# Two layer norms with variance, root and reciprocal taken with tokens on the partitions

**Profile.** One profiled execution on the slowest core, in us unless ns is written; L12 is line 12 of the kernel. 1 busy time (PEld: TensorE's weight loads), 2 busy tenths in 40 slices (PEclk: granted clock), 3 DMA queues, 4 the chain that ended last, 5 costly groups with the idle time before them and its releaser, 6 DMA issues. The chain is left out here.

```text
span 2133.5 us, 29280 instructions
## 1 busy us (share of the span) xinstructions
PE 1853.7 (87%) x9983; PEld 1296.8 (61%) x9984; DVE 1214.4 (57%) x2730; ACT 752.6 (35%) x1777; POOL 106.6 (5%) x98
## 2 busy tenths in 40 slices
PE   1788879899857989899769999999997987999996
PEld 1333334365516778778547666666663446999996
DVE  6677754365665767667677666666663325333332
ACT  1255520444321444344334343444332312332221
POOL 0000000000000000000000000000000000233332
PEclk7899965999875999999989999999999995999998
DMA  5000000000141411112100000000007004122222
GB/s 153 30 1 1 1 1 14 11 1 1 51 127 62 139 39 60 39 39 59 42 1 1 1 1 1 0 0 1 1 1 275 1 21 143 28 34 34 35 34 62
DMA packets 51265, 82.48 MB, mean 39 GB/s; under 512 B 4161, under 2 KB 31047, under 8 KB 50838
## 3 DMA queue, kind: packets, MB, share of 16 engines
q1 hardware_dynamic: 43154, 70.82, 10.7%
q0 software_dynamic: 7488, 10.23, 3.1%
q10 hardware_dynamic: 532, 0.25, 0.1%
HBM read 71.34 MB, written 12.04 MB: 39 GB/s over the span
## 5 line engine op out<-in xcount | busy, mean ns | idle before, releaser
L1125 PE MATMUL bank<-tail_parts 128*128 128x512 f32 x2592 | 622.8, 399 | 47.5 <-DVE tail_parts L1532 17.3
L1125 PEld LDWEIGHTS bank<-tail_parts 128*128 128x128 f32 x2592 | 487.5, 191 | 162.3 <-issue 46.2
L1116 ACT ACTIVATE tail_parts<-arena 128x512 fp32r<-128x512 f32 (+1 forms) x241 | 125.4, 554 | 177.9 <-DVE arena L1547 139.2
L2454 ACT ACTIVATE arena<-bank,arena 128x128 f32<-128x128 f32 x312 | 89.3, 369 | 207.8 <-PE bank L2427 107.0
L2427 PE MATMUL bank<-arena,tail_experts 128*128 128x128 f32 x1248 | 145.7, 275 | 0.0
L2427 PEld LDWEIGHTS bank<-arena,tail_experts 128*128 128x128 f32 x1248 | 142.5, 192 | 0.1
L1749 PE MATMUL bank<-arena 128*128 128x512 f32 x256 | 124.5, 612 | 8.6 <-DVE arena L1894 8.6
L1823 ACT ACTIVATE arena<-bank 32x128 f32<-32x128 f32 x256 | 68.8, 269 | 162.7 <-PE bank L1775 158.0
L396 PE MATMUL bank<-arena 128*64 128x384 f32 x512 | 97.9, 503 | 29.4 <-ACT arena L401 29.4
L2478 DVE COPY tail_experts<-arena 128x2048 f32 x39 | 47.9, 1228 | 107.2 <-PE bank L2427 107.2
L1809 ACT ACTIVATE arena<-bank,arena 128x512 f32<-128x512 f32 x128 | 87.9, 689 | 55.7 <-PE bank L1125 50.6
(11 more groups left out here) (324 smaller groups left out, 2660.7 us busy)
## 6 DMA issues: line engine op xcount, KB each, us to landing
arena<-router_weights SPq DMA_DIRECT2D x32, 512.0 KB, 4.9
arena<-in_L_ffn_W_dram SPq DMA_DIRECT2D x16, 512.0 KB, 8.2
arena<-in_L_ffn_W_dram SPq DMA_DIRECT2D x8, 1024.0 KB
arena<-in_L_cond_qkv_w_dram SPq DMA_DIRECT2D x1, 6144.0 KB, 23.0
arena<-in_x_dram SPq DMA_DIRECT2D x2, 1024.0 KB, 11.0
arena<-in_L_ffn_w_gate_up_dram SPq DMA_DIRECT2D x1, 2048.0 KB, 18.9
arena<-in_L_ffn_we_dram SPq DMA_DIRECT2D x1, 2048.0 KB, 10.5
tail_experts<-in_L_cond_ffn_w_dram SPq DMA_DIRECT2D x2, 1024.0 KB, 6.3
```

The source lines that it names most:

```text
L1116: return nc.scalar.activation(high, x, ACT.Copy) if by_act else nc.vector.tensor_copy(high, x)
L1125: last = nc.tensor.matmul(to, w(a, k), x(b, k), start=start and k == 0 and i == 0, stop=stop and k == chunks - 1 and i == 2)
L2454: nc.scalar.activation(to[:, a, :], of[:, a * P:(a + 1) * P], ACT.Gelu, bias=m.biasB[:, bass.ds(e * HC + (at + a), 1)]).then_inc(out, 1)
```

**Starting point.**

| | before |
|---|---|
| time, median of 3 runs | 2138.76 us (2136.54 to 2139.05) |
| the profiled execution's own time | 2135.27 us |
| its span | 2133.5 us |
| TensorE busy (PE) | 1853.7 us, 87% of the span |
| VectorE busy (DVE) | 1214.4 us, 57% |
| ScalarE busy (ACT) | 752.6 us, 35% |
| first norm, `phase_mix2`, from its first mean to its last affine step | 614.82 to 649.32 us |
| granted TensorE clock, 614 to 650 us | 0.78 |
| second norm, `phase_norm3`, from its first mean to its last shift | 1045.93 to 1085.82 us |
| granted TensorE clock, 1045 to 1086 us | 0.75 |
| centring, normalising, and each half of `modulate` (128x1024) | 1.22 us each |
| affine step of `phase_mix2` (two of 128x512) | 1.00 us |

**Reference program.**

```python
def _L2_cond_ref(inputs, ...):
    ...
    x = inputs + proj
    mu = jnp.mean(x, axis=-1, keepdims=True)
    var = jnp.mean((x - mu) ** 2, axis=-1, keepdims=True)
    out = (x - mu) / jnp.sqrt(var + EPS) * ln_gamma + ln_beta
    return out

def _L3_cond_ref(x, timestep_embed, ...):
    ...
    def _ln(x):
        mu = jnp.mean(x, axis=-1, keepdims=True)
        var = jnp.var(x, axis=-1, keepdims=True)
        return (x - mu) * jax.lax.rsqrt(var + EPS)
    ...
    x1 = _ln(x) * (1.0 + scale1) + shift1
```

**Change tried.** Both norms get a new helper. The mean stays as it was. For the variance the squares are now the stationary operand, in eight 128x128 pieces for each tile, and one column of the constant is the moving one, so that the variances of 512 tokens lie in four columns with tokens on the partitions. Root and reciprocal work on 128x4. Four products per tile, of a column repeated 128 times with the identity, spread the result over all partitions into a bank of its own. The order is new: two means are issued ahead, then on TensorE the variance of n, the mean of n+2, the spread of n, and on VectorE the reciprocal of n, the affine step of n-1, the centring of n+1, the normalising of n. There are three centred buffers in place of two, and root and reciprocal have two small buffers each.

```diff
+def layernorm_by_rows(nc, m, src, bufs, banks, finished):
+    sem = m.sem
+    s = Names()
+    (s.mean, s.centered, s.squared, s.var, s.std, s.rstd, s.normed, s.spread) = (
+        sem(f"norm_{k}") for k in (
+            "mean", "centered", "squared", "var", "std", "rstd", "normed", "spread"))
+    M, V, R = banks
+    parts = TILE // P
+    first = lambda v: v[:, 0:parts]
+    def pe_mean(eng, n):
+        wait(eng, s.centered, n)
+        for k in range(KD):
+            last = nc.tensor.matmul(M[:, :], m.mean, src(n)[:, k, :], start=k == 0, stop=k == KD - 1)
+        last.then_inc(s.mean, 1)
+    def pe_var(eng, n):
+        eng.wait_ge(s.squared, n + 1)
+        wait(eng, s.std, n)
+        for i in range(parts):
+            for k in range(KD):
+                last = nc.tensor.matmul(V[:, i:i + 1], bufs.sq[:, k, i * P:(i + 1) * P], m.mean[:, 0:1],
+                                        start=k == 0, stop=k == KD - 1)
+        last.then_inc(s.var, 1)
+    def pe_spread(eng, n):
+        eng.wait_ge(s.rstd, n + 1)
+        wait(eng, s.normed, n)
+        for i in range(parts):
+            last = nc.tensor.matmul(R[:, i * P:(i + 1) * P], bufs.rstd[n % 2][:, i:i + 1].to_broadcast([P, P]), m.ident,
+                                    start=True, stop=True)
+        last.then_inc(s.spread, 1)
+    def act(eng, n):
+        eng.wait_ge(s.centered, n + 1)
+        wait(eng, s.var, n)
+        nc.scalar.activation(bufs.sq, bufs.xc[n % 3], ACT.Square).then_inc(s.squared, 1)
+        eng.wait_ge(s.var, n + 1)
+        wait(eng, s.rstd, n - 1)
+        nc.scalar.activation(bufs.std[n % 2], first(V), ACT.Sqrt, bias=m.eps_ln).then_inc(s.std, 1)
+    def dve_center(eng, n):
+        eng.wait_ge(s.mean, n + 1)
+        finished(eng, n - 2)
+        nc.vector.tensor_tensor(bufs.xc[n % 3], src(n), M[:, :].unsqueeze(1).to_broadcast([P, KD, TILE]),
+                                ALU.subtract).then_inc(s.centered, 1)
+    def dve_rstd(eng, n):
+        eng.wait_ge(s.std, n + 1)
+        wait(eng, s.spread, n - 1)
+        nc.vector.reciprocal(bufs.rstd[n % 2], bufs.std[n % 2]).then_inc(s.rstd, 1)
+    def dve_norm(eng, n):
+        xc = bufs.xc[n % 3]
+        eng.wait_ge(s.spread, n + 1)
+        eng.wait_ge(s.squared, n + 1)
+        nc.vector.tensor_tensor(xc, xc, R[:, :].unsqueeze(1).to_broadcast([P, KD, TILE]), ALU.mult).then_inc(s.normed, 1)
+    def pe(eng, ready=None, beside=None):
+        for n in range(2):
+            if ready:
+                ready(n)
+            pe_mean(eng, n)
+        for n in range(NT):
+            pe_var(eng, n)
+            if n + 2 < NT:
+                if ready:
+                    ready(n + 2)
+                pe_mean(eng, n + 2)
+            pe_spread(eng, n)
+            if beside and n:
+                beside(n - 1)
+        if beside:
+            beside(NT - 1)
+    def dve(eng, affine):
+        dve_center(eng, 0)
+        dve_center(eng, 1)
+        for n in range(NT):
+            dve_rstd(eng, n)
+            if n:
+                eng.wait_ge(s.normed, n)
+                affine(n - 1, bufs.xc[(n - 1) % 3])
+            if 0 < n < NT - 1:
+                dve_center(eng, n + 1)
+            dve_norm(eng, n)
+        eng.wait_ge(s.normed, NT)
+        affine(NT - 1, bufs.xc[(NT - 1) % 3])
+    s.pe, s.act, s.dve = pe, act, dve
+    return s
+def row_buffers(c):
+    bufs = Names()
+    bufs.xc, bufs.sq = [c(KD, TILE) for _ in range(3)], c(KD, TILE)
+    bufs.std, bufs.rstd = ([c(TILE // P) for _ in range(2)] for _ in range(2))
+    return bufs

...
-    bufs = ln_buffers(c)
+    bufs = row_buffers(c)
     assert c.place[0] <= ADA_W
     s = Names()
     (s.sums, s.wT, s.wT_out, s.qw, s.keys, s.keys_out, s.sq, s.scores, s.rms, s.rrms, s.scored, s.max, s.shifted,
...
             "sums", "wT", "wT_out", "qw", "keys", "keys_out", "sq", "scores", "rms", "rrms", "scored",
             "max", "shifted", "exp", "total", "rtotal", "attn", "attn_bcast", "weighted", "attended",
             "proj", "added", "out"))
-    ln = layernorm(nc, m, 0, lambda n: tokens(yT, n), bufs, bank[6:8])
+    ln = layernorm_by_rows(nc, m, lambda n: tokens(yT, n), bufs, bank[5:8], lambda dve, tiles: wait(dve, s.out, tiles))
     groups = lambda v: v.rearrange("p (b n) -> p b n", n=NB2)
     spread = lambda v: v.unsqueeze(2).to_broadcast([1, B, NB2])
 
...
                     last = nc.tensor.matmul(bank[1][:, g * B:(g + 1) * B], woT[:, k, g * P:(g + 1) * P], attT[:, k, :],
                                             start=k == 0, stop=k == KD - 1)
             last.then_inc(s.proj, 1)
-            for n in range(NT + 1):
-                if n < NT:
-                    if n % 2 == 0:
-                        pe.wait_ge(s.added, n // 2 + 1)
-                    ln.pe(pe, n)
-                if n:
-                    ln.pe_var(pe, n - 1)
+            ln.pe(pe, ready=lambda n: pe.wait_ge(s.added, n // 2 + 1))
 
         @block.sync
         def _(sp):
...
                                            .to_broadcast([P, B // 2, T]), ALU.add)
                 last.then_inc(s.added, 1)
             dve.wait_ge(s.added, 2)
-            for n in range(NT + 1):
-                if n < NT:
-                    wait(dve, s.out, n - 1)
-                    ln.dve_center(dve, n)
-                if n:
-                    xn = ln.dve_norm(dve, n - 1)
-                    for k in range(KD):
-                        g, b = BIAS_A["gamma"] + k, BIAS_A["beta"] + k
-                        last = v.tensor_scalar(tokens(yT, n - 1)[:, k, :], xn[:, k, :], m.biasA[:, g:g + 1],
-                                               m.biasA[:, b:b + 1], ALU.mult, ALU.add)
-                    last.then_inc(s.out, 1)
+            def affine(n, xn):
+                for k in range(KD):
+                    g, b = BIAS_A["gamma"] + k, BIAS_A["beta"] + k
+                    last = v.tensor_scalar(tokens(yT, n)[:, k, :], xn[:, k, :], m.biasA[:, g:g + 1],
+                                           m.biasA[:, b:b + 1], ALU.mult, ALU.add)
+                last.then_inc(s.out, 1)
+
+            ln.dve(dve, affine)
 
 
 def router(nc, m, turn, logits, experts, top, c, factor, normalize, ready):
...
 
     sem, bank = m.sem, m.bank
     c = carver(m.arena, WL2)
-    bufs = ln_buffers(c)
+    bufs = row_buffers(c)
     s_mod = sem("norm3_modulated")
-    ln = layernorm(nc, m, 0, lambda n: tokens(xT, n), bufs, bank[6:8])
+    ln = layernorm_by_rows(nc, m, lambda n: tokens(xT, n), bufs, bank[5:8], lambda dve, tiles: wait(dve, s_mod, 2 * tiles))
 
     with nc.Block() as block:
         @block.sync
...
 
         @block.tensor
         def _(pe):
-            ln.pe(pe, 0)
-            for n in range(1, NT + 1):
-                if n < NT:
-                    ln.pe(pe, n)
-                ln.pe_var(pe, n - 1)
+            ln.pe(pe)
 
         @block.scalar
         def _(act):
...
 
         @block.vector
         def _(dve):
-            ln.dve_center(dve, 0)
-            for n in range(1, NT + 1):
-                if n < NT:
-                    wait(dve, s_mod, 2 * (n - 1))
-                    ln.dve_center(dve, n)
-                xn = ln.dve_norm(dve, n - 1)
-                modulate(nc, dve, m, xn, n - 1, SHIFT1, SCALE1, tokens(yT, n - 1), s_mod, 2 * n - 1)
+            def affine(n, xn):
+                modulate(nc, dve, m, xn, n, SHIFT1, SCALE1, tokens(yT, n), s_mod, 2 * n + 1)
+
+            ln.dve(dve, affine)
             dve.wait_ge(s_mod, 2 * NT)
 
 
```

**After the run.** The kernel needs nearly the same time, 0.31% more.

The changed kernel takes 2144.64 us (median of 7 runs, 2142.82 to 2148.63), the kernel before beside it 2139.0 us (2136.34 to 2141.12). The ratio is 1.0031 with a 95% interval of 1.0019 to 1.0043: slower, with medians 5.6 us apart. This ratio and those of the experiments are each to runs of the kernel before on the same chip. The profiled execution took 2146.37 us and its span is 2144.6 us, 11.1 us over the span of before.

What follows compares the result with a forecast made beforehand. VectorE was taken to bound the norms; the new ring would end them 8 us earlier at the higher clock or 6.6 us later at the lower. Expecting mostly the lower, a net loss of about 2.5 us gave 2141 us, between 2134 and 2148.

Steps and rivals of the forecast that it cites:

- VectorE bounds the norms of before: In both norms VectorE sets the pace, 6.82 us from one reciprocal to the next, while TensorE waits.
- 26.8 us of reciprocals: In the two norms, VectorE time of eight of twelve wide reciprocals, replaced by four-column divisions that cost almost nothing.
- a ring through four engines: In both norms, each tile's steps wait on one another in turn: 7.5 us at the higher clock, 11.9 at the lower.
- The prices: Step times in the norms' ring, such as a mean of 1.88 us at the higher clock and 3.6 at the lower.
- The first end: Both norms together end 8 us earlier if the clock stays up.
- The second: Both norms together end 6.6 us later if the clock is low from the fourth mean on.
- One-column products: In the norms, these and idle spells of 3 to 4 us a tile were expected to bring the lower clock.
- a net loss of about 2.5 us: Expected for the norms, with the lower clock for most of the second half.
- the right side: The forecast of 2141 us was slower than before; slower by more than 0.2% had chance 0.36, faster 0.18.
- the outcome given the best chance: Whole kernel: a time within 0.2% of the kernel before, chance 0.46.
- The clock decides: In the norms, TensorE's clock level settles gain or loss; if it stays up through both, the kernel takes 2131 us.

Runs made afterwards that it cites:

- Two edits: The new form in the first norm alone, ratio 1.0022, and in the second norm alone, ratio 1.0041, each against the kernel before.
- one more profile: The kernel before with only the second norm put into the new form: 2146.86 us, ratio 1.0041.

**Why the prediction held the time and was wrong in where it goes.**

The main cause of the outcome: the two norms end earlier, not later, and attention behind them runs longer because TensorE's granted clock falls more often at its idle spells, seven times in place of four. In the two profiles the norms together gained 2.0 us (34.5 to 35.2 and 39.9 to 37.2), and attention went from 527.0 to 534.3 us with TensorE busy 500.6 in place of 492.5 us on the same records. That it is the start that counts, and not the new code, is shown by waiting: 2.5 us of VectorE work ahead of attention brought the changed kernel from 2144.64 down to 2141.12 us and its attention to 530.0 us, and, with extra products that nothing waits for keeping TensorE busy in the norms, from 2140.56 to 2134.51 us (ratios to the kernel before of 1.0009, at least 0.9999, and 0.998, at most 0.9994). The first of these two pairs has intervals that overlap (at least 1.0019 and at most 1.0024); a price of the new code would have put the delayed kernel at 1.0031 or more.

- *VectorE bounds the norms of before, and 26.8 us of reciprocals go.* Right: VectorE's busy time in the two norms fell from 29.2 and 32.7 us to 16.1 and 19.6 us.
- *The new order is a ring through four engines, 7.5 us a tile at the higher clock and 11.9 us at the lower.* Right as a mechanism. One turn in the trace of the changed kernel took 9.71 us, with the mean at the lower clock and the variance at the higher; with extra products that keep TensorE busy it took 7.20 us. Of the 26.8 us the norms kept 2.0; those products brought 6.0 more, which the lower clock had cost, and the rest went into the ring, in which VectorE now waits. The prices held too, though the 3.6 us for a mean at the lower clock came from a row of a variance of the same shape: means there took 3.75 to 3.78 us.
- *Both norms end 8 us earlier if the clock stays up, 6.6 us later if it is low from the fourth mean on.* The first end agrees: with the extra products, and a clock that was up for most of the norms, they took 32.2 and 34.2 us, 8.0 us less than before. The second was leaned on too far: the fourth mean was at the lower clock, but the variance of the third tile ran at the higher one again in each norm (1.84 us), only the last was at the lower (3.57 us), and the norms ended 2.0 us earlier. One-column products were thus not enough to keep the clock low.
- *So a net loss of about 2.5 us, in the norms.* This is the step that failed. The sum of the norms was 4.5 us too high, and the rest of the kernel was taken as unchanged, which it was not: +7.2 us in attention and +4.6 us behind it in the profiles. The predicted 2141 us had the right side for the wrong reason: the measured 2144.64 us came from a term that wasn't in the sum. That it lies in the range of 2134 to 2148 us is luck as far as the mechanism goes, and the outcome given the best chance, a time within 0.2%, did not come.
- *The clock decides.* Right, but the place where it decided most is attention, behind the norms, where an equal idle spell of 2.67 us was followed by eighteen products that took 4.38 us in the kernel before and 5.90 us in the changed one.

Whether this averages out over runs is only in part clear. Runs of one kernel differ by more than the change is worth: 29 runs of the kernel before took 2134.37 to 2143.51 us, with a granted clock over the whole run of 0.917 in the fastest and 0.910 in the slowest. Yet its medians in four groups of 7 to 29 runs agree within 0.9 us (2138.11 to 2139.02), so that a kernel keeps a centre of its own. The traces show one place where runs stand alike: in the eight profiles the clock's first fall lies anywhere from 24.4 to 26.9 us into the program, but from the first norm's first mean to the clock's next rise it is 3.9 to 4.1 us in all of them. The Trainium skill, "TensorE: Matmul & The Clock Gate", section "What's actually happening", says that the chip's activity window runs free and is not reset by a kernel's start. The spread of the first fall agrees; that the spread is gone by the norm is what the traces add. How the stretches before the norm bring it about was not tried. Nor does it last: from the first norm's first mean to the second's, over the same code, the changed kernel took 431.8 us and the kernel with only the first norm changed 430.2 us. So the attention of one profile is one draw of several, and the worth of a shift has to be read from medians.

What stays open: each kernel has one profile, so that the 5.6 us between the medians are not themselves divided among the stages. The extra 4.6 us behind attention (1.6 us until the feed-forward's first product, 3.0 us in the experts) come from one pair of traces and were not tested. In the kernel with untouched norms, 1.2 us of delay ahead of attention gave a ratio of 1.0014 (1.0003 to 1.0025), which doesn't tell a cost of the shift from the bare delay; so the loss was taken away by a shift in the changed kernel, but not shown to be brought about by one in the kernel before.

**What to carry to other kernels.**

Where a chain of short steps replaces long work on one engine, sum the chain as a ring and at both clocks; if the lower one governs, products that nobody waits for, in the idle spells, can be cheaper than the idle spells (6.0 us less in these two norms). A stage that waits a few microseconds at fixed places can lose or gain as much as a small change is worth from a shift of its start alone: before a change of some 0.2% is judged, compare the busy time of the untouched stages' same records, and move their start by a microsecond or two to see what the shift does by itself.

**What the runs showed of the hardware that was not expected.**

Added waiting made a kernel faster: 2.5 us of it ahead of attention took 3.5 us off the changed kernel and 6 us off the one with the extra products. Two edits that cost 0.22% and 0.41% when made alone cost 0.31% together. And the same stage with the same 2,944 records on TensorE saw its clock fall four to seven times, and took 527.0 to 534.3 us, as its start moved by some microseconds (538.2 us in one more profile, with a stop of 2.24 us that nothing in it explains).
